# Paired query projection, a semaphore for the residual rows, and a hinted loop branch in a token, mixing and memory-attention tower

**Trace summary.** The page is one execution under the profiler, slowest core; times in us unless marked ns, Lnnn a source line. Parts: engine busy times, 40 slices in busy tenths (PEclk is TensorE's granted clock), DMA queues, the critical chain, the costliest instruction groups (busy, mean ns, idle before and its releaser), DMA issues. The chain is left out here.

```text
span 12261.8 us, 228041 instructions
## 1 busy us (share of the span) xinstructions
PE 11201.2 (91%) x48572; PEld 6319.5 (52%) x49515; DVE 10577.9 (86%) x45616; ACT 5951.0 (49%) x13853; POOL 4919.9 (40%) x5410
## 2 busy tenths in 40 slices
PE   6379999999999999999999999999999999999997
PEld 5244555555555555555555555555555555555554
DVE  2499899999989899998999999999999999999962
ACT  1134455555555555555555555555555555555553
POOL 5454344443434334343443434344343434344320
PEclk9999999999999999999999999999999999999997
DMA  4144445444444544444444444544454454445441
GB/s 111 31 111 118 120 115 127 110 122 113 117 123 116 125 110 121 114 116 124 114 120 117 123 113 113 127 114 125 113 123 112 118 122 115 126 110 123 112 116 36
DMA packets 1401545, 1390.69 MB, mean 113 GB/s; under 512 B 680451, under 2 KB 1256424, under 8 KB 1350632
## 3 DMA queue, kind: packets, MB, share of 16 engines
q1 hardware_dynamic: 1258984, 1089.28, 35.9%
q0 software_dynamic: 141056, 284.50, 9.1%
HBM read 1188.55 MB, written 202.13 MB: 113 GB/s over the span
## 5 line engine op out<-in xcount | busy, mean ns | idle before, releaser
L1133 DVE SCALAR_TENSOR_TENSOR W<-ps,E 128x512 f32<-128x512 f32 x6144 | 4158.6, 677 | 1082.7 <-PE ps L691 509.2
L585 POOL DMA_INDIRECT scratch_s<-pick_d,gidx x4096 | 4276.1, 1044 | 1169.8 <-issue 1070.7
L890 ACT ACTIVATE E<-ps 128x512 f32<-128x512 f32 x6144 | 3538.4, 592 | 2080.8 <-PE ps L686 1959.2
L702 PE MATMUL ps_o<-W,table_s 128*128 128x512 f32 x8192 | 4203.4, 597 | 4.1 <-ACT E L890 0.6
L581 POOL TENSOR_TENSOR order_p<-order_p 128x1 f32<-128x1 f32 x1024 | 379.4, 371 | 5469.5 <-DVE gidx L1436 5423.8
L686 PE MATMUL ps<-scratch_s,sel_s 128*128 128x512 bf16 x6074 | 2323.6, 383 | 228.5 <-issue 101.2
L691 PE MATMUL ps<-scratch_s,sel_d 128*128 128x512 bf16 x5271 | 2030.2, 385 | 152.3 <-DVE W L1133 135.3
L702 PE MATMUL ps_o<-W,scratch_s 128*128 128x512 f32 x4096 | 2088.6, 594 | 0.2
L716 PEld LDWEIGHTS ps_g<-gweight,scratch_s 128*128 128x128 f32 x8192 | 1395.5, 195 | 1308.1 <-issue 1238.5
L702 PEld LDWEIGHTS ps_o<-W,table_s 128*128 128x128 f32 x8192 | 1575.1, 192 | 582.1 <-issue 82.0
L691 PEld LDWEIGHTS ps<-scratch_s,sel_d 128*128 128x128 bf16 x6144 | 757.9, 123 | 1355.7 <-DVE W L1133 797.2
(11 more groups left out here) (243 smaller groups left out, 13398.6 us busy)
## 6 DMA issues: line engine op xcount, KB each, us to landing
scratch_s<-rows_d SPq DMA_DIRECT2D x3072, 128.0 KB, 5.1
table_s<-tab_d SPq DMA_DIRECT2D x256, 1024.0 KB
scratch_s<-tab_d SPq DMA_DIRECT2D x128, 1024.0 KB, 5.4
rows_d<-rowsT_s SPq DMA_DIRECT2D x128, 768.0 KB
scratch_s<-pick_d,gidx POOLq DMA_INDIRECT x4096
kv_c<-kv_d SPq DMA_DIRECT2D x128, 512.0 KB
kv_d<-kv_out SPq DMA_DIRECT2D x192, 256.0 KB
kv_d<-kv_g SPq DMA_DIRECT2D x128, 128.0 KB, 1.9
```

What stands on the lines that cost most here:

```text
L585: g.indirect_dma_start(picks[:, h, n, :], None, pick_d[h], bass.IndirectOffsetOnAxis(gidx[:, par, at:at + 1], 0)).then_inc(S[f"pick{h}_in{ ...
L702: mm(PO[:, :], table_of(j), W[:, j % WD, :], start=c == 0, stop=c == CHUNKS - 1).then_inc(S["pv_done"], 1)
L890: a(E[:, j % ED, :], PS[j % PSN][:, :], ACT.Exp).then_inc(S["exp_ready"], 1)
L1133: v.scalar_tensor_tensor(W[:, j % WD, :], PD[j % PDN][:, :], float(TOPK), E[:, j % ED, :], op0=ALU.is_lt, op1=ALU.mult).then_inc(S["weight ...
```

**Old kernel.**

| what | value |
|---|---|
| time, median of 3 runs | 12242.08 us |
| the profiled execution: its own time, its span | 12263.52 us, 12261.8 us |
| granted TensorE clock, mean of the span | 0.983 |
| PE busy | 11201.2 us, 91% |
| DVE busy | 10577.9 us, 86% |
| ACT busy | 5951.0 us, 49% |
| POOL busy | 4919.9 us, 40% |
| mean HBM traffic | 113 GB/s |

**Computes.**

```python
q = (x @ Wq).reshape(b, n, HEADS, DIM) * DIM ** (-0.5)          # 8 heads of 64
kv_scores, indices = _pk(x, Wq_pk, pk_keys)                     # top 16 of 64 x 64 keys per head
k = einsum('bnhk,bnhkd->bnhd', kv_scores, keys_table[ind])      # weighted rows of two tables
v = einsum('bnhk,bnhkd->bnhd', kv_scores, values_table[ind])
sim = where(causal, einsum('bihd,bjhd->bhij', q, k), neg)
out = einsum('bhij,bjhd->bhid', softmax(sim), v)
return out.transpose(0, 2, 1, 3).reshape(b, n, HEADS * DIM) @ Wo
h = h + _L0_ffn_ref(_layernorm(h), ...)                         # h is the residual
```

**Patch.**

- The queries are made at slot 1 alone, by four matmuls whose weights are the 128 columns of two heads, into one full bank; one ScalarE copy moves 128 x 512 values where two moved 64 x 512. The two one-column matmuls (`fence`) ahead of the query groups are gone.
- Odd heads now lie in partitions 64 to 127 of qT, so their keys are put into the upper half of the tables and their values into the lower half; the heads are taken in the pairs (0, 2), (1, 3), (4, 6), (5, 7), and the output weights wo_f are loaded to both halves.
- The load of h1_c has a semaphore of its own, on which only the residual sum on VectorE waits.
- The loop of 59 turns is opened with `hint_back_edge=True` on every engine.

```diff
-        qT = sb("qT", [C, HEADS, T], F32)
+        qT = sb("qT", [P, HEADS // 2, T], F32)
 ...
+                            at = (kv + x) % 2 * C          # x: parity of the head, in order_tables
 ...
-                    sp.dma_start(h1_c[:, :], h1_d[...]).then_inc(S["c_in"], 16)
+                    sp.dma_start(h1_c[:, :], h1_d[...]).then_inc(S["h1_in"], 16)
 ...
             def attend(s, c):                              # TensorE
-                for q, at in ((0, 1), (1, 5)):
-                    if s == at:
-                        if q == 0:
-                            pe.wait_ge(S["c_in"], 48 * (c + 1))
-                            wait(pe, S["res_ok"], c)
-                        else:
-                            pe.wait_ge(S["q_ok"], 2 * c + 1)
-                        fence(XC[:, 0:1])
-                        for h in range(4):
-                            last = mm(XC[0:C, h * T:(h + 1) * T], wq_t[:, (4 * q + h) * C:(4 * q + h + 1) * C],
-                                      xnT_c[:, :], start=True, stop=True)
-                        last.then_inc(S["q_mm"], 1)
+                if s == 1:
+                    pe.wait_ge(S["c_in"], 32 * (c + 1))
+                    wait(pe, S["res_ok"], c)
+                    for pair in range(HEADS // 2):
+                        last = mm(XC[:, pair * T:(pair + 1) * T], wq_t[:, 2 * pair * C:2 * (pair + 1) * C],
+                                  xnT_c[:, :], start=True, stop=True)
+                    last.then_inc(S["q_mm"], 1)
 ...
-                        for h in range(2):
-                            last = mm(XC[:, h * T:(h + 1) * T], qT[:, 2 * hg + h, :], kv_c[0:C, 2 * hg + h, :],
+                        lo = hg % 2 * C
+                        for x, h in enumerate(ATT_HEADS[hg]):
+                            last = mm(XC[:, x * T:(x + 1) * T], qT[lo:lo + C, h // 2, :], kv_c[lo:lo + C, h, :],
                                       start=True, stop=True)
 ...
             def attend(s, c):                              # ScalarE
-                for q, at in ((0, 3), (1, 7)):
-                    if s == at:
-                        act.wait_ge(S["q_mm"], 2 * c + q + 1)
-                        a(qT[:, 4 * q:4 * q + 4, :], XC[0:C, :]...), ACT.Copy).then_inc(S["q_ok"], 1)
+                if s == 3:
+                    act.wait_ge(S["q_mm"], c + 1)
+                    a(qT[:, :, :], XC[:, :].rearrange("p (h t) -> p h t", h=HEADS // 2), ACT.Copy).then_inc(S["q_ok"], 1)
 ...
-                    dve.wait_ge(S["c_in"], 48 * (c + 1))
+                    dve.wait_ge(S["h1_in"], 16 * (c + 1))
 ...
-    with eng.Fori(4, B // 2 - 1) as i:
+    with eng.bass.Fori(4, B // 2 - 1, engines=bass.OrderedEngineSet([eng.engine]), hint_back_edge=True) as i:
```

More of the change, by code:

```diff
@@ L47 @@
 ATT_SLOTS = (9, 22, 35, 48)
+ATT_HEADS = ((0, 2), (1, 3), (4, 6), (5, 7))
 SIDE0_ROWS, SIDE1_ROWS = 4 * CI, 4 * CJ
@@ L292, in tower @@
         pair_eq pair_mul fold_step spread_ok relay_mm gidx_ok gweight_ok order_ok gmm gkv_ok gkv_w
-        rows_tr rows_c rows_w c_in q_mm q_ok
+        rows_tr rows_c rows_w c_in h1_in q_mm q_ok
         att_mm vo_mm vo_ok masked_ok nmax_ok aexp_ok rsum_ok att_ok att_tr attT_ok o_mm res_ok out_w
@@ L326, in _ @@
             sp.dma_start(wq_t[:, :], Wq).then_inc(S["loads_q"], 16)
-            sp.dma_start(wo_f[C:P], Wo_ffn.rearrange("(h d) n -> d h n", h=HEADS)).then_inc(S["loads_q"], 16)
+            for lo in (0, C):
+                sp.dma_start(wo_f[lo:lo + C], Wo_ffn.rearrange("(h d) n -> d h n", h=HEADS)).then_inc(S["loads_q"], 16)
             sp.dma_start(pkq[0:C], Wq_pk).then_inc(S["loads_q"], 16)
@@ L349, in order_tables @@
             def order_tables(lo, hi):
[L350 to L357, removed]
+                with sp.Fori(lo // 2, hi // 2) as pair:
+                    for x in range(2):
+                        h = sp.snap(2 * pair + x)
+                        for kv, tab in enumerate((keys_v, vals_v)):
+                            at = (kv + x) % 2 * C
+                            for j in range(CJ):
+                                for i2 in range(NI):
+                                    sp.dma_start(
+                                        tab_d[h, j * CI:(j + 1) * CI].rearrange(
+                                            "i (g i2) d -> i g i2 d", i2=NI)[:, :, i2, at:at + C],
+                                        tab[h, j, :, :, i2, :]).then_inc(S["tab_w"], 16)
             for g in range(PICKED):
                 for kv, tab in enumerate((keys_table, values_table)):
-                    sp.dma_start(pick_d[g][:, kv * C:(kv + 1) * C],
+                    at = (kv + DENSE + g) % 2 * C
+                    sp.dma_start(pick_d[g][:, at:at + C],
                                  tab[(DENSE + g) * NUM_KV:(DENSE + g + 1) * NUM_KV, :]).then_inc(S["tab_w"], 16)
@@ L471, in window @@
                 if Ld:
-                    sp.dma_start(h1_c[:, :], h1_d[bass.ds(at, 1)].rearrange("a t c -> (a t) c")).then_inc(S["c_in"], 16)
+                    sp.dma_start(h1_c[:, :], h1_d[bass.ds(at, 1)].rearrange("a t c -> (a t) c")).then_inc(S["h1_in"], 16)
                 if last:
@@ L600, in _ @@
             pe.wait_ge(S["loads_w"], 48)
-            pe.wait_ge(S["loads_q"], 18 * 16)
+            pe.wait_ge(S["loads_q"], 19 * 16)
             for k in range(4):
@@ L793, in attend @@
                         if hg == 0:
-                            pe.wait_ge(S["q_ok"], 2 * c + 2)
+                            pe.wait_ge(S["q_ok"], c + 1)
                         else:
                             pe.wait_ge(S["attT_ok"], n)
-                        for h in range(2):
-                            last = mm(XC[:, 256 + h * C:256 + (h + 1) * C], kv_c[C:P, 2 * hg + h, :],
-                                      wo_f[C:P, 2 * hg + h, :], start=True, stop=True)
+                        lo = C - hg % 2 * C
+                        for x, h in enumerate(ATT_HEADS[hg]):
+                            last = mm(XC[:, 256 + x * C:256 + (x + 1) * C], kv_c[lo:lo + C, h, :],
+                                      wo_f[lo:lo + C, h, :], start=True, stop=True)
                         last.then_inc(S["vo_mm"], 1)
@@ L973, in attend @@
             def attend(s, c):
-                for q, at in ((0, 3), (1, 7)):
-                    if s == at:
-                        act.wait_ge(S["q_mm"], 2 * c + q + 1)
-                        a(qT[:, 4 * q:4 * q + 4, :], XC[0:C, :].rearrange("p (h t) -> p h t", h=4), ACT.Copy).then_inc(
-                            S["q_ok"], 1)
+                if s == 3:
+                    act.wait_ge(S["q_mm"], c + 1)
+                    a(qT[:, :, :], XC[:, :].rearrange("p (h t) -> p h t", h=HEADS // 2), ACT.Copy).then_inc(S["q_ok"], 1)
                 for hg, base in enumerate(ATT_SLOTS):
@@ L1090, in _ @@
                     v.tensor_copy(eT2[0:C], PD[0][0:C, :]).then_inc(S["emb_c2"], 1)
-            dve.wait_ge(S["loads_q"], 18 * 16)
+            dve.wait_ge(S["loads_q"], 19 * 16)
             step(v.tensor_scalar(mixes[C:P, 0:3], mixes[C:P, 0:3], -1.0, 1.0, ALU.mult, ALU.add))
```

**Forecast.** The prediction took TensorE to bound the steady stretch, with VectorE close behind. Savings of about 115 us (queries), 60 us (wait) and 65 us (hint) summed to 240 us, giving 12000 us, range 11860 to 12120 us.

**Outcome.** Faster: a run takes 2.3% less time than it did.

The changed kernel takes 11960.32 us (median of 8 runs, 11949.37 to 11971.07) against 12248.13 us for the kernel before in the same comparison (median of 8, 12214.18 to 12265.42). The ratio is 0.9766, with a 95% interval of 0.9754 to 0.9778: 288 us, or 2.3%, faster, where 240 us was forecast.

What follows compares the result with a forecast made beforehand.

Steps and rivals of the forecast that it cites:

- TensorE bounds the loop where the change acts: Steady stretch: TensorE busy 9467 of 10000 us; at the start of a window the other engines wait for it.
- ScalarE and VectorE stalling at the loop's end: Loop's end: besides TensorE, idle on "issue", ScalarE and VectorE were said to stall there too.
- The hint: Loop branch: if the loop's start is fetched early, about 65 us go; it may also do nothing.
- The query matmuls: Queries in each block: 2.22 us become 1.3 us, saving 0.9 us for each of 128 blocks, about 115 us.
- VectorE as close behind: Steady stretch: VectorE busy 9132 us, so not every microsecond taken from TensorE must reach the end.
- The wait for the residual rows: TensorE's wait, some 140 us in all: a third to a half goes, 60 us with the lower clock.
- The strongest way to slower: Loop branch: hint adds a stall at 58 taken branches, 440 us against 175 saved, about 12510 us; slower overall: chance 0.06.

**Why the prediction was right, and where two of its terms were wrong.**

The main cause of the gain of 288 us is the hint on TensorE's loop branch. With the hint on TensorE alone the kernel took 12056.67 us, 166 us less than the 12222.84 us of the kernel before beside it; with it on the four other engines it took 12236.67 us, ratio 1.0005, no change. With the hint on all it took 12057.69 us, 190 us less than the 12247.31 us of the kernel before beside it.

TensorE bounds the loop where the change acts: this held. The prediction spoke of ScalarE and VectorE stalling at the loop's end too; that their own branches cost nothing is shown by the hint on all engines but TensorE, which changed nothing, and by the hint on TensorE alone, whose profiled execution is as short as with the hint on all (spans 12051.8 and 12058.9 us).

The hint was forecast at 65 us, and that was the failed term. It was sized from one row, TensorE's 93 us of "issue" (idle time with no releaser in the profile) in 10000 us, with a discount for what might lie elsewhere. The runs show 166 to 190 us. First, there was nothing to take off. In the kernel before, 75 us of that row are the stop at the branch and 18 us are not, but another 20 us of the stop stand in the row of waits for ScalarE's result E. With the hint on the four other engines, where the stop stays and no record is missing, it is 89.6 us in 57 stops, 1.57 us each, which makes 93 us in 59 turns. Second, the clock fell behind some of the stops, another 0.25 us for each pair of windows. Third, the wait for the loads in the other window of the turn, which has no branch, shrank too: from 1.77 to 1.28 us, and the clock loss behind it from 1.34 to 0.94 us, between the kernel with the hint on the four others and the one with it on TensorE. The three make 2.6 us a pair, 161 us in 62 pairs, and the second and third were left out of the hint's term.

Why the third comes about is not shown. The queue q8 carries TensorE's instructions, as only a hint on TensorE empties it (506 packets from 1500 to 11500 us with the hint on the four others, 1 with it on TensorE). Without that hint one of these packets starts in the last 5 us ahead of those queries in each of the 56 turns of that stretch, and with it none. The output store that is issued just before the last of the loads landed after 3.97 us (median) without the hint and 3.38 us with it. That fits loads that land earlier for want of these transfers; no run took the packets away and left the stop.

The Trainium skill says on the page "Runtime: NRT & Kernel Launch", in "Instruction fetch mechanics", that a taken branch whose target is not in the fetched window forces a DMA fetch before execution goes on. The trace agrees in kind: TensorE stood idle 1.57 us at each branch without its hint and not at all with it.

The query matmuls were forecast at 1.3 us for four in place of 2.22 us for eight, 115 us in all. They took 1.09 us, so the step was sound and a little too careful: 1.13 us in each of 128 blocks, 145 us of TensorE's time. But it does not all reach the end. The paired queries alone saved about 100 us (12147.51 us against 12247.31), and 62 us when added to the hint, since about 15 us behind the queries in every window TensorE meets a stretch where VectorE is busy 11.90 of 12 us, and waits there for W, VectorE's product. These waits rose from 115.7 to 197.5 us in 10000 with the pairs alone. In the windows of 3000 to 7000 us they take back 0.74 us of the 1.13 us; 0.4 us in each of 128 windows is 50 us, near the 62. The prediction named VectorE as close behind, and yet took nothing off for it.

The wait for the residual rows was forecast to lose a third to a half, 60 us, because the load of keys and values (kv_c), issued 3.7 us earlier on the same queue, is still needed. This mechanism held: with a semaphore of its own for the residual rows the wait did not go but became one for kv_c, 118.1 to 78.1 us in 10000. Part of even that fall may belong to the one profiled execution of the kernel before: with the hint on the four other engines, at no gain in time, the same wait read 104.4 us. The size depends on what else is in: 97 us alone (interval 60 to 131 us, from the ratio), 36 us as the last of the three (11995.88 to 11960.32 us).

So the total was inside the range, 48 us from the forecast gain of 240, in part by luck, because errors of opposite sign met: the hint gave over 100 us more than its term, pairs and semaphore, added behind it, 53 and 24 us less than theirs. The parts overlap: alone they save 97, 190 and 100 us, 387 in all, and together 288.

The strongest way to slower, a hint that makes the branch worse, did not come: no stop of TensorE near the branch is left.

**What to carry to other kernels.**

When an engine that bounds a long loop shows idle time on "issue" once in every turn, look at its own loop branch first, count the stops turn by turn in the timeline, since missing records move some of them to another row and add idle time that was not there, and try a hint on that engine; the same hint on engines that do not bound the loop bought nothing here. Price an idle time together with the lower clock that follows it, and look whether a wait elsewhere in the turn shrinks with it. And when the second engine is busy over 90% of the stretch, look some microseconds past the place where work is removed: a stretch that the second engine fills takes part of it back.

**What the runs showed of the hardware that was not expected.**

The hint did not only remove the stop, it also removed transfers. Without it 559 packets of 16 KB came on TensorE's instruction queue, 504 of them in the 56 turns from 1500 to 11500 us, 9 a turn; with it 37 in the whole execution and 1 in that stretch. The hint on the other engines took their queue from 946 to 598 packets, at no gain in time. Whether TensorE's instructions are really not fetched again or their transfers only go unrecorded is open.

Some waits ahead of the queries fell in every variant, also where nothing was done to them: from 2.05 to 1.73 us a pair of windows with the paired queries alone, and to 1.77 us with the hint on the four engines that gained nothing by it. The profiled execution of before, 12263.52 us, is at the slow end of its runs (12196 to 12274 us over all comparisons), and its granted clock of 0.983 is the lowest of a spread up to 0.988, so part of what it shows at these waits is its own.
